# Three feature towers of a recommender kernel: one step for all of them, against one step for each pair

## What was changed

Each pair of towers gets a step of its own: steps 2, 5 and 8. All of them use banks 6 and 7 alone. The step before each closes these two banks early in its last term; ScalarE parks the first sums, and VectorE adds the later ones to what is parked. The step's 36 products on banks 0 to 5 stand between the stages of the tower, its 12 on banks 6 and 7 behind it. Loads of feature rows wait for the stores that they need, round by round, and round 3's load moves one step forward in the queue. At the end two banks instead of four get their parked sums back.

```diff
--- before.py
+++ after.py
@@ -49,8 +49,9 @@
     SQUARE_STEP = LAST - 1
     assert STEPS == 129 and ROUNDS[STEP_ROUND[SQUARE_STEP]][0] == SQUARES
 
-    CLOSE_STEP = 4
-    TOWER_STEP = CLOSE_STEP + 1
+
+    TOWER_STEPS = (2, 5, 8)
+    SPARE = 6
     W_RING = 4
     CHUNK = 1000
     N_CHUNKS = CARD // CHUNK
@@ -141,7 +142,7 @@
         head_b1 = sb("head_b1", [P, NT])
         head_w2 = sb("head_w2", [P, NT])
         head_b2 = sb("head_b2", [1, 1])
-        parked = sb("parked", [P, 4, HALF])
+        parked = sb("parked", [P, 2, HALF])
 
         summed = tower_in_t[:, 0:2, :].rearrange("p a (b n) -> p (a b) n", n=HALF)
         score = tower_in_t[:, 2, :].rearrange("p (h n) -> p h n", n=HALF)
...
@@ -335,14 +337,14 @@
                 return [2 * t + lane % 2 for lane in range(32)]
             return [lane // m * m + t for lane in range(32)]
 
-        END_ORDER = [4, 5, 6, 7, 0, 1, 2, 3]
+        END_ORDER = [6, 7, 0, 1, 2, 3, 4, 5]
         QUARTERS = [(0, 0), (0, 1), (1, 0), (1, 1)]
 
         def cols(h):
             return slice(h * HALF, (h + 1) * HALF)
 
-        def tower_bank(p, h):
-            return 4 + 2 * (p % 2) + h
+        def tower_bank(h):
+            return SPARE + h
 
         block = ctx.enter_context(nc.Block())
 
@@ -386,8 +388,8 @@
                 sp.wait_ge(w_tail_ready, s + 1 - W_RING)
                 load_weights(sp, s)
 
-                late = STEP_ROUND.index(3) + 2
-                r = {late - 2: None, late: 3}.get(s, STEP_ROUND[s] if s == FIRST[STEP_ROUND[s]] else None)
+                late = FIRST[3] + 1
+                r = {late - 1: None, late: 3}.get(s, STEP_ROUND[s] if s == FIRST[STEP_ROUND[s]] else None)
                 if r is None:
                     continue
                 if r == 2:
@@ -396,8 +398,9 @@
                     sp.wait_ge(feat_stored[2], 16)
                 if r == 4:
                     sp.wait_ge(feat_stored[0], 16)
-                    for n in range(2, 2 + N_PAIRS):
-                        sp.wait_ge(feat_stored[n], 16)
+                    sp.wait_ge(feat_stored[3], 16)
+                if r == 5:
+                    sp.wait_ge(feat_stored[4], 16)
                 if r >= 4:
                     sp.wait_ge(prod_ready, FIRST[r - 2])
                 load_rows(sp, r)
@@ -522,55 +525,47 @@
             act.wait_ge(first_lane_ready, NH)
             act.dma_start(feat_rows(S_OUT, [[1, S_OUT]]), rows[0:P:4, 0, 0, :]).then_inc(feat_stored[1], 16)
 
-            for s in range(2, TOWER_STEP + 1):
-                split_weights(s)
-                split_products(s)
-
-            for n in range(4):
-                act.wait_ge(bank_closed, n + 1)
-                nc.scalar.copy(parked[:, n, :], psum[:, 4 + n, :]).then_inc(bank_parked, 1)
-
             act.wait_ge(pairs_loaded, (2 + F - 1 + 2) * 16)
             act.wait_ge(pool_consts, 3)
 
             def tower_inputs(p):
                 for h in range(NH):
                     act.wait_ge(transposed, NH * p + h + 1)
-                    nc.scalar.copy(tower_in_t[:, p, cols(h)], psum[:, tower_bank(p, h), :]).then_inc(in_t_ready, 1)
+                    nc.scalar.copy(tower_in_t[:, p, cols(h)], psum[:, tower_bank(h), :]).then_inc(in_t_ready, 1)
 
             def tower_hidden(p):
                 for h in range(NH):
                     act.wait_ge(layer1_done, NH * p + h + 1)
-                    nc.scalar.activation(hidden[:, p, cols(h)], psum[:, tower_bank(p, h), :], ACT.Relu,
+                    nc.scalar.activation(hidden[:, p, cols(h)], psum[:, tower_bank(h), :], ACT.Relu,
                                          bias=bias1[:, p:p + 1]).then_inc(hidden_ready, 1)
 
             def tower_features(p):
                 for h in range(NH):
                     act.wait_ge(layer2_done, NH * p + h + 1)
-                    nc.scalar.activation(feat[:, p, cols(h)], psum[0:2 * S_OUT, tower_bank(p, h), :], ACT.Identity,
+                    nc.scalar.activation(feat[:, p, cols(h)], psum[0:2 * S_OUT, tower_bank(h), :], ACT.Identity,
                                          bias=bias2[:, p:p + 1]).then_inc(feat_ready, 1)
                 act.wait_ge(feat_ready, NH * (p + 1))
                 act.dma_start(feat_rows(64 * (p + 1), [[1, 64]]), feat[:, p, :]).then_inc(feat_stored[2 + p], 16)
 
-            tower_inputs(0)
-            tower_inputs(1)
-            tower_hidden(0)
-            tower_hidden(1)
-            tower_features(0)
-            tower_features(1)
-            tower_inputs(2)
-            tower_hidden(2)
-            tower_features(2)
-
-            for s in range(TOWER_STEP + 1, STEPS):
+            for s in range(2, STEPS):
+                p = TOWER_STEPS.index(s - 1) if s - 1 in TOWER_STEPS else None
+                if p == 0:
+                    for n in range(NH):
+                        act.wait_ge(bank_closed, n + 1)
+                        nc.scalar.copy(parked[:, n, :], psum[:, SPARE + n, :]).then_inc(bank_parked, 1)
                 split_weights(s)
+                if p is not None:
+                    tower_inputs(p)
                 split_products(s)
+                if p is not None:
+                    tower_hidden(p)
+                    tower_features(p)
 
             act.wait_ge(head_loaded, 48)
             for n, bank in enumerate(END_ORDER):
-                if bank >= 4:
+                if bank >= SPARE:
                     act.wait_ge(bank_summed, n + 1)
-                    ins = nc.scalar.activation(hidden[:, bank // NH, cols(bank % NH)], summed[:, bank - 4, :], ACT.Relu)
+                    ins = nc.scalar.activation(hidden[:, bank // NH, cols(bank % NH)], summed[:, n, :], ACT.Relu)
                 else:
                     act.wait_ge(bank_done, n + 1)
                     ins = nc.scalar.activation(hidden[:, bank // NH, cols(bank % NH)], psum[:, bank, :], ACT.Relu,
@@ -745,6 +740,12 @@
                 else:
                     ins.then_inc(x_tail_ready, 1)
 
+            def add_parked(p):
+                for n in range(NH):
+                    dve.wait_ge(bank_closed, NH * p + n + 1)
+                    v.tensor_tensor(parked[:, n, :], parked[:, n, :], psum[:, SPARE + n, :], ALU.add
+                                    ).then_inc(bank_added, 1)
+
             sum_weights(0)
             early_product(0)
             early_product(1)
@@ -764,23 +765,20 @@
             for s in range(2, STEPS):
                 if has_sum(s):
                     sum_weights(s)
+                if s - 2 in TOWER_STEPS[1:]:
+                    add_parked(TOWER_STEPS.index(s - 2))
                 weight_tails(s - 1)
-                if s == TOWER_STEP + 1:
-
-                    product_tails(s - 1)
-                    spread_lower(s)
-                else:
-                    spread_lower(s)
-                    product_tails(s - 1)
+                spread_lower(s)
+                product_tails(s - 1)
                 multiply(s)
             weight_tails(LAST)
             product_tails(LAST)
 
             dve.wait_ge(head_loaded, 48)
-            for n in range(4):
+            for n in range(NH):
                 dve.wait_ge(bank_done, n + 1)
-                nt = (4 + n) // NH
-                v.scalar_tensor_tensor(out=summed[:, n, :], in0=psum[:, 4 + n, :], scalar=head_b1[:, nt:nt + 1],
+                nt = (SPARE + n) // NH
+                v.scalar_tensor_tensor(out=summed[:, n, :], in0=psum[:, SPARE + n, :], scalar=head_b1[:, nt:nt + 1],
                                        in1=parked[:, n, :], op0=ALU.add, op1=ALU.add).then_inc(bank_summed, 1)
             for n, bank in enumerate(END_ORDER):
                 nt, h = bank // NH, bank % NH
@@ -834,7 +832,7 @@
                 return pe.matmul(psum[:, bank, :], w[:, parity, u, nt * P:(nt + 1) * P], x[:, parity, u, cols(h)],
                                  start=start, stop=stop)
 
-            def step_products(step, parity):
+            def step_products(step, parity, closing=False):
                 pe.wait_ge(w_head_ready, step + 1)
                 pe.wait_ge(x_head_ready, step + 1)
                 for u in range(2):
@@ -845,8 +843,12 @@
                     for bank in range(8):
                         product(bank, 1, parity, u)
                 pe.wait_ge(x_tail_ready, step + 1)
+                if closing:
+                    for bank in (6, 7):
+                        product(bank, 2, parity, 0)
+                        product(bank, 2, parity, 1, stop=True).then_inc(bank_closed, 1)
                 for u in range(2):
-                    for bank in range(8):
+                    for bank in range(6 if closing else 8):
                         ins = product(bank, 2, parity, u)
                 ins.then_inc(steps_done, 1)
 
@@ -905,85 +907,64 @@
                         ins = product(bank, term, 0, u, start=u == 0 and term == 0)
             ins.then_inc(steps_done, 1)
 
-            for step in range(1, CLOSE_STEP):
-                step_products(step, step % 2)
-
```

(95 more changed lines are left out.)

## What the kernel has to compute

```python
dense_out = jnp.maximum(dense_features @ dw1 + db1, 0.0) @ dw2 + db2
matches = sparse_features[:, :, None] == tokenizers[None, None, :]
idx = jnp.argmax(matches, axis=2)
gathered = emb_tables[jnp.arange(emb_tables.shape[0])[None, :], idx]
h = jnp.maximum(jnp.einsum('bfe,feh->bfh', gathered, sw1) + sb1, 0.0)
sparse_out = jnp.einsum('bfh,fho->bfo', h, sw2) + sb2
concat = jnp.concatenate([dense_out, sparse_out.reshape(sparse_out.shape[0], -1)], axis=1)
outer = jnp.einsum('bi,bj->bij', concat, concat)
flattened = outer.reshape(concat.shape[0], -1)
logits = jnp.maximum(flattened @ pw1 + pb1, 0.0) @ pw2 + pb2
return jax.nn.sigmoid(logits).squeeze()
```

## The kernel as it stood

| | |
|---|---|
| median of 3 runs | 1462.1 us (1458.28 to 1472.73) |
| profiled execution, its time and its span | 1458.62 us, 1456.9 us |
| TensorE (PE) busy | 1435.2 us, 99% of the span |
| VectorE (DVE) busy | 1195.3 us, 82% |
| ScalarE (ACT) busy | 398.7 us, 27% |
| TensorE's share of the chain that ended last | 97% |
| TensorE's granted clock, mean; from 100 to 110 us | 0.996; 0.83 |
| VectorE in a step: sum of weights, tail of weights, two shuffles, multiply, tail of products | 1230, 1220, 2 x 1346, 2301, 2283 ns |

### Its profile

How to read it: one execution, slowest core, us unless ns; L and a number is a source line. 1 busy time by engine, 2 the same in 40 slices (tenths; PEclk the granted TensorE clock), 3 DMA queues, 4 the chain that set the end, 5 groups by cost and what they waited for, 6 DMA issues and landing times.

```text
span 1456.9 us, 15121 instructions
## 1 busy us (share of the span) xinstructions
PE 1435.2 (99%) x6254; PEld 1173.3 (81%) x6254; DVE 1195.3 (82%) x1062; ACT 398.7 (27%) x305; POOL 74.0 (5%) x69
## 2 busy tenths in 40 slices
PE   6989999999999999999999999999999999999999
PEld 3857888888888888888888888888888888888886
DVE  4929988888888888888888888888888888888884
ACT  3343222232232232232232222222222322322323
POOL 6850000000000000000000000000000000000000
PEclk9999999999999999999999999999999999999999
DMA  6534433343423523523225223253232332234420
GB/s 173 152 94 132 144 115 103 110 132 108 141 97 110 149 87 111 148 88 113 86 89 171 86 98 104 87 159 101 86 105 97 115 110 92 87 107 123 144 87 1
DMA packets 70208, 161.84 MB, mean 111 GB/s; under 512 B 13095, under 2 KB 13095, under 8 KB 70184
## 3 DMA queue, kind: packets, MB, share of 16 engines
q1 hardware_dynamic: 67248, 157.65, 34.6%
q0 software_dynamic: 2112, 2.89, 0.9%
q10 hardware_dynamic: 824, 1.07, 0.3%
HBM read 160.52 MB, written 1.05 MB: 111 GB/s over the span
## 4 chain that ended last, share of the span: by engine, by line
PE 97%; DMA 1%; ACT 1%; DVE 0%; SPq 0%; issue 0%; ACTq 0%; DVEq 0%
PE psum L834 96%; DMA rows<-features_dram 1%; DMA w_d<-in_L_rec_dw 0%; PE psum L824 0%; PE psum L938 0%; PE psum L826 0%; DMA features_dram<-feat 0%; DVE prod L706 0%; DVE prod L718 0%; ACT x_head L479 0%; PE psum L944 0%; PE psum L932 0%; PE psum L899 0%; PE psum L813 0%; ACT result L581 0%
## 5 line engine op out<-in xcount | busy, mean ns | idle before, releaser
L834 PE MATMUL psum<-x_head,w_head 128*128 128x512 f32 x2056 | 497.0, 391 | 4.4 <-ACT x_head L492 2.3
L834 PE MATMUL psum<-x_head,w_tail 128*128 128x512 f32 x2056 | 495.9, 390 | 0.0
L834 PE MATMUL psum<-x_tail,w_head 128*128 128x512 f32 x2056 | 495.1, 390 | 0.0
L834 PEld LDWEIGHTS psum<-x_head,w_head 128*128 128x128 f32 x2056 | 387.0, 188 | 88.7 <-ACT w_head L474 3.9
L834 PEld LDWEIGHTS psum<-x_head,w_tail 128*128 128x128 f32 x2056 | 387.0, 188 | 82.2 <-issue 1.9
L834 PEld LDWEIGHTS psum<-x_tail,w_head 128*128 128x128 f32 x2056 | 386.7, 188 | 81.7 <-issue 1.3
L474 ACT CAST w_head<-w_ij 128x1024 fp32r<-128x1024 f32 x129 | 135.6, 1051 | 969.7 <-PE psum L834 969.1
L706 DVE STREAM_SHUFFLE prod<-rows 128x1024 f32<-128x1024 f32 x252 | 326.0, 1346 | 0.0
L687 DVE TENSOR_TENSOR w_tail<-w_ij,w_head 128x1024 fp32r<-128x1024 f32 x129 | 157.4, 1220 | 199.3 <-ACT w_head L474 199.2
L718 DVE TENSOR_TENSOR prod<-prod,rows 128x2048 f32<-128x2048 f32 x126 | 289.9, 2301 | 6.5 <-ACT rows L519 6.5
L693 DVE TENSOR_TENSOR x_tail<-prod,x_head 128x2048 fp32r<-128x2048 f32 x128 | 292.2, 2283 | 1.6 <-ACT x_head L479 1.6
(11 more groups left out here) (72 smaller groups left out, 80.8 us busy)
## 6 DMA issues: line engine op xcount, KB each, us to landing
w_ij<-in_L_rec_pw SPq DMA_DIRECT2D x255, 256.0 KB, 3.0
w_ji<-in_L_rec_pw SPq DMA_DIRECT2D x119, 512.0 KB, 4.8
rows<-features_dram SPq DMA_DIRECT2D x39, 512.0 KB
w_ji<-in_L_rec_pw SPq DMA_DIRECT2D x15, 256.0 KB, 4.7
rows<-features_dram SPq DMA_DIRECT2D x28, 128.0 KB
tower_in<-in_L_rec_emb_tables,row POOLq DMA_INDIRECT x48, 3.3
features_dram<-feat ACTq DMA_DIRECT2D x3, 256.0 KB, 3.0
w_ij<-in_L_rec_pw POOLq DMA_DIRECT2D x2, 256.0 KB, 4.5
```

Of the source, the lines that this page charges most:

```text
L834: return pe.matmul(psum[:, bank, :], w[:, parity, u, nt * P:(nt + 1) * P], x[:, parity, u, cols(h)], start=start, stop=stop)
```

## A guess before measuring

TensorE, busy 99% of the span, bounds the kernel; 8.5 us of waits and slower products less 0.5 for VectorE is 8 off 1462.1, so 1454; with the profiled execution 3.5 below that median, likeliest 1452.5 us, range 1447 to 1460.

## Timing with the edit

Faster: a run takes 1.1% less time than it did.

The changed kernel takes 1451.13 us in the median of 11 runs (1449.74 to 1457.37), the kernel before, run beside it, 1465.6 us (11 runs, 1458.28 to 1474.78). The ratio is 0.9894, with a 95% interval of 0.9866 to 0.9922. The two profiled executions differ by less: spans of 1456.9 and 1449.4 us, 7.5 us apart, where the medians are 14.5 apart; the profiled run of before was one of its shortest, and this spread of the kernel before turned out to be half of the matter. Of the changed kernel's runs nine lie between 1449.74 and 1452.02 us, two at 1456.88 and 1457.37.

What follows compares the result with a forecast made beforehand.

Steps and rivals of the forecast that it cites:

- What bounds the kernel: Whole kernel: TensorE is busy 99% of the span, and an ordinary step of 48 products takes 10.88 us.
- the tower work: Step 5 before: 24 transposes, three first layers and three second layers, together 13.4 us, which stay after the change.
- What is hidden after: Steps 2, 5 and 8: ScalarE's copies lie behind 4 to 12 products each; round 3's rows load about 30 us earlier.
- VectorE's additions: Steps 5 and 8: additions to parked sums must end about 2.7 us in, about 1 us to spare; 0.5 us allowed.
- The strong way to a slower kernel: Steps 5 and 8: additions queue behind shuffles, transposes wait up to 12 us, clock falls, about 1479 us; slower 0.05.
- The 8 us off: Around the towers of step 5: 8.5 us that can go, less 0.5 for VectorE, taken off 1462.1.
- a wait of 4.72: Step 5 before: TensorE waits 4.72 us for the last gathers, which the change can remove.
- a wait of 1.28: Before the products of step 6: 1.28 us, their rows landing 11.97 us after the load was issued; can go.
- 2.5 us of slower products: Around the two waits of steps 5 and 6: some 2.5 us lost at a granted clock of 0.83; can go.
- The low chance given to over 1%: Whole kernel: faster by over 1% was given 0.12, within 1% 0.83.

## Looking back

### Why the prediction was right in its range, and half of the gain was not in its sum

The main cause of the measured 14.5 us (0.9894, interval 0.9866 to 0.9922): the kernel before had TensorE ask, within 33 us, for all 48 gathers of GpSimd and for the first pair's features to go out to HBM and come back as rows; it waited, and the clock fell with the idle time. The changed kernel asks for one pair's gathers in each of three steps and has the rows loaded 31 us earlier (68.01 for 98.66), and its trace has no such wait. With every such wait taken away and all towers left in one step, the kernel before took 1450.97 us, 0.9889 of the kernel before beside it, where the changed one has 0.9894. So the gain is those waits and what follows them; a share of the order of the products or of the number of parked banks doesn't show.

- **What bounds the kernel, and the work that stays: right.** It was said that TensorE bounds it at 10.88 us a step and that the tower work, put at 13.4 us, only moves. After, three tower steps cost 4.73 us each beyond an ordinary step, 14.2 together; in one step without waits it was 14.1. The term was 0.7 to 0.8 us short, on both sides of the change.
- **What is hidden after: right.** ScalarE's copies and the round trip through HBM lie behind products, and TensorE waits nowhere between 53 and 144 us.
- **VectorE's additions, put at 1 us to spare and a cost of 0.5: harmless.** They ended 1.9 us ahead of the transposes in steps 5 and 8 and cost nothing. The strong way to a slower kernel, additions stuck behind shuffles that wait for rows, did not come, as the load of round 3's rows was issued at 68.01 us instead of 98.66.
- **The 8 us off, from a wait of 4.72, a wait of 1.28 and 2.5 us of slower products: right for the execution that it was read from, by two small errors that cancel.** From step 2 to step 9 the two profiles differ by 7.9 us. What could go was put at 8.5 us; TensorE's rows give 32.98 for step 5 before (85.39 to 118.37) and 24.98 for it without waits, so it was 8.0, and the slower products 2.0. The 0.5 taken off for VectorE was not needed. But the two waits are not terms that can be had one by one. With the wait for the last gathers taken away alone, the other grew from 1.28 to 7.87 us in the trace, and step 6 started at 118.76 instead of 118.37 (ratio 0.9987, interval 0.9955 to 1.0018). The chain of waits before had said so: it ran through the store, the load of 11.97 us, the shuffles and step 6, and not through the gathers. TensorE's row at the start of step 5, and the chain from the store to the last piece of work ahead of step 6:

```profile
85.39 1.91 PE L932 MATMUL psum<-ident,tower_in 128*128 128x128 f32 x16
```

```profile
95.65 2.99 DMA features_dram<-feat
...
111.31 2.66 DVE prod L706 x2
...
116.32 1.91 ACT x_head L479
```

- **The term that was mis-sized is the wait for the gathers, taken from one trace.** It was put at 4.72 us, from a profile of 1458.62 us; the kernel's runs reach 1475. A traced run of 1475.24 us shows what a long run holds. It is of the kernel before with the last pair's gathers told to wait for the first transposes, which in this run were done before GpSimd came so far. TensorE waited 6.93 us for the second pair's gathers and 12.94 for the third's, 19.9 in all, and step 6 started 16.75 us later than in the profile that the sum was made from, as much as this run is longer (16.6). With the second and third pair made from the first pair's gathers, and the wait for the rows left in, the runs came together, 1459.91 to 1464.10, and the median was 1461.33 where the kernel before had 1468.13 beside it: 6.8 us by the medians, 5.4 by the ratio (0.9963, interval 0.9938 to 0.9989) for the gathers. Taking the rows away as well brought 1450.97, another 10.4 us by medians of two calls. In the trace with the rows left in, 8.57 us were idle time at step 6, and 2.1 its first 16 products at a low clock (5.71 us for 3.63). The shares hang on the order: with the rows stored early alone the kernel took 1458.05, 9.3 us below the 1467.31 beside it.
- **What makes the gathers late.** GpSimd took 0.94 us for a gather when VectorE was idle (81.84 to 98.07 us in the first trace of the kernel before) and often beside its shuffles. Beside five instructions with two inputs in a row (71.74 to 80.71 us there) four gathers took 1.9 us each. In the traced run of 1475.24 us four gathers took 6.46 to 7.63 us each beside such rows of instructions, and the second pair's last gather left GpSimd at 93.13 us instead of 77.06. That VectorE's instructions hold the gathers up is read from this overlap: no run moved them away. Why a gather gets in between two of them in one run and not in another stays open.
- **What is left in the changed kernel.** Two of its 11 runs, 1456.88 and 1457.37 us, are some 5 us above the slowest of the other nine; neither was traced, and their cause is not shown. In the traced run of 1475.24 us the second pair's gathers landed at 94.54 us, and the changed kernel asks for them at 93.40: an estimate from these two rows is that gathers as late as that would still make it wait about 1 us.
- **The low chance given to over 1%.** It came of the same reading: with 8 us and a base of 1462.1 from three runs it looked out of reach. The measured gain is over 1% only just, and its interval reaches below. With more runs the base was 1465.6, and the predicted 1452.5 was 1.4 us from the measured median. That it came so near is in part luck: it stood for a gain of 9.6 us where 14.5 was measured, off a base that was 3.5 us too low.

The Trainium skill (GPSIMD Engine Reference, 1. Specifications) states that GpSimd shares its SBUF interfaces with VectorE and that instructions of VectorE with two SBUF inputs contend. The traces here agree: 0.94 us a gather beside an idle VectorE, up to 9.79 us beside five such instructions in a row. By the gathers of 1.9 us beside another such row, the contention doesn't hold a gather for the whole row each time.

### What to carry to other kernels

Where the first consumer of a slow producer decides the schedule, give each part of the product its own consumer, as late as its own deadline allows, before shortening any wait: of two waits that lie in parallel, the one that ends first gives little alone (a ratio of 0.9987 here, against 0.9949 for the other). Read the spread of the times before the sum is made: if the profiled run is one of the shortest, the waits for transfers in it can be lower bounds, as 4.72 us was here where a long run had 19.9. Gathers that GpSimd issues beside a busy VectorE can need slack of several times their usual length: here 32 of them were 16 us later in a long run than in a short one.

### What the runs showed of the hardware

- One gather of GpSimd took 0.94 us or 1.9 us in most rows, and in six rows 6.46 to 9.79 us, where VectorE ran four or five two-input instructions with no gap; five of these six ended 0.8 to 1.0 us after a shuffle or idle time came. The same row of VectorE's instructions let gathers in between in one run and not in another: in the first trace of the kernel before a gather that began 0.02 us ahead of it took 0.94 us, in a trace of a kernel that waits for neither the last gathers nor the rows of the towers one that began 0.03 us ahead of it took 9.79.
- TensorE's granted clock is one of two levels, 1.00 or 0.50 (1.2 GHz), in every stretch that has no change in it. It fell within an idle time of 8.57 us and was 0.50 when work came back, and the first 16 products took 5.71 us instead of 3.63. The Trainium skill (TensorE: Matmul & The Clock Gate, Part 1: The HAM clock gate) names the same two states; the traces agree, with 0.50 in the stretch from 96 to 100 us of the run with the wait put back.
- A wait put back into the changed kernel was 6.45 us long in a traced run of 1458.33 us, 7.2 us over the traced run of the changed kernel. The median of the twelve runs is 10.1 us over; how long the wait was in the others is not known.
